# Another order of VectorE's work between two convolutions, and a later start of ScalarE's interleaved units

**Profiler page.** How to read it: one execution, slowest core, us unless ns; L and a number is a source line. 1 busy time by engine, 2 the same in 40 slices (tenths; PEclk the granted TensorE clock), 3 DMA queues, 4 the chain that set the end, 5 groups by cost and what they waited for, 6 DMA issues and landing times.

```text
span 3446.7 us, 55128 instructions
## 1 busy us (share of the span) xinstructions
PE 3136.2 (91%) x19742; PEld 2583.1 (75%) x19742; DVE 2542.3 (74%) x2989; ACT 2345.0 (68%) x3745; POOL 209.0 (6%) x376
## 2 busy tenths in 40 slices
PE   4648999899998999989998999989999899999998
PEld 2347778778797787876877787977878768887877
DVE  7967978689677897689776896868966888853040
ACT  3446877568676687657776586765877668765654
POOL 1001000100011000110000100010001100011001
PEclk9879999999999999999999999999999999999999
DMA  5354312823056321652227331472315622161002
GB/s 154 129 181 120 103 67 58 232 85 113 32 133 182 98 92 25 188 147 82 78 36 227 109 108 53 95 206 88 111 27 155 173 91 78 34 197 56 1 4 39
DMA packets 89062, 360.63 MB, mean 105 GB/s; under 512 B 15072, under 2 KB 15216, under 8 KB 88656
## 3 DMA queue, kind: packets, MB, share of 16 engines
q1 hardware_dynamic: 65600, 270.63, 24.2%
q0 software_dynamic: 23184, 86.33, 11.6%
HBM read 198.83 MB, written 150.99 MB: 101 GB/s over the span
## 4 chain that ended last, share of the span: by engine, by line
PE 49%; DVE 17%; issue 15%; DMA 9%; ACT 9%; POOL 0%; DVEq 0%; SPq 0%; ACTq 0%; POOLq 0%
PE banks L1139 10%; PE banks L1140 10%; DVE feat L847 9%; PE banks L1167 6%; DMA accs<-acc 5%; PE banks L1157 4%; PE banks L1231 4%; PE banks L1149 3%; DMA feat<-feats_d 3%; PE banks L1173 3%; PE banks L1174 3%; PE banks L1187 2%; DMA res<-in_x 2%; ACT ring L526 2%; DVE feat L1003 1%
## 5 line engine op out<-in xcount | busy, mean ns | idle before, releaser
L847 DVE SCALAR_TENSOR_TENSOR feat<-xin,wt,feat 128x1152 f32<-128x1152 f32 x1116 | 1502.4, 1410 | 25.1 <-ACT feat L578 23.2
L1139 PE MATMUL banks<-e_hi,wp_a 128*96 128x384 f32 x1728 | 617.7, 358 | 137.8 <-DVE x L949 79.8
L1140 PE MATMUL banks<-e_lo,wp_b 128*96 128x384 f32 x1728 | 612.4, 355 | 0.0
L1139 PE MATMUL banks<-e_hi,a_a 128*96 128x384 f32 (+1 forms) x1728 | 588.2, 341 | 0.0
L1140 PE MATMUL banks<-e_lo,a_b 128*96 128x384 f32 x1584 | 536.9, 339 | 0.0
L526 ACT ACTIVATE ring<-e_hi 32x777 fp32r<-32x777 f32 x552 | 470.0, 851 | 6.5
L1139 PEld LDWEIGHTS banks<-e_hi,wp_a 128*96 128x96 f32 x1728 | 298.8, 173 | 183.5 <-issue 124.9
L1167 PEld LDWEIGHTS banks<-mats,z 96*96 96x96 f32 x3072 | 314.9, 179 | 75.8 <-issue 46.1
L1167 PE MATMUL banks<-mats,z 96*96 96x96 f32 x3072 | 317.7, 262 | 20.8 <-ACT z L619 20.8
L1140 PEld LDWEIGHTS banks<-e_lo,wp_b 128*96 128x96 f32 x1728 | 299.4, 173 | 30.1
L1139 PEld LDWEIGHTS banks<-e_hi,a_a 128*96 128x96 f32 (+1 forms) x1728 | 279.5, 162 | 28.4 <-issue 1.2
(11 more groups left out here) (169 smaller groups left out, 5033.1 us busy)
## 6 DMA issues: line engine op xcount, KB each, us to landing
feats_d<-feat SPq DMA_DIRECT2D x160, 576.0 KB, 2.9
feat<-feats_d SPq DMA_DIRECT2D x160, 576.0 KB, 6.0
xin<-in_xp SPq DMA_DIRECT2D x48, 688.5 KB, 6.3
feat<-in_x SPq DMA_DIRECT2D x64, 432.0 KB, 5.4
res<-in_x POOLq DMA_DIRECT2D x96, 288.0 KB, 4.1
out<-x POOLq DMA_DIRECT2D x96, 288.0 KB, 3.2
out<-res POOLq DMA_DIRECT2D x96, 288.0 KB, 4.4
xin<-in_xp SPq DMA_DIRECT2D x48, 229.5 KB, 6.8
```

The lines of the kernel that those rows point to most:

```text
L847: dve.scalar_tensor_tensor(out=dst, in0=src, scalar=wt[:, third(ch), d * KT + k:d * KT + k + 1], in1=dst, op0=ALU.mult, op1=ALU.add).then_ ...
L1139: pe.matmul(dst, w_a[0:lanes, t, :], rows(e_hi, a0, n, dx, lanes), start=(t == CENTRE_FIRST[0]), stop=False)
L1140: pe.matmul(dst, (w_a if lanes == C else w_b)[0:lanes, t, :], rows(e_lo, a0, n, dx, lanes), start=False, stop=False)
```

**Old kernel.**

- time before, median of 3 runs (lowest to highest): 3445.56 us (3445.18 to 3446.71)
- the profiled execution's own time, and its span: 3448.3 us, 3446.7 us
- TensorE matmul, busy: 3136.2 us, 91%
- VectorE, busy: 2542.3 us, 74%
- ScalarE, busy: 2345.0 us, 68%
- DMA over the span: 360.63 MB, mean 105 GB/s
- load of a stored map chunk, `feat<-feats_d` x160: 576.0 KB, 6.0 us from issue to landing
- load of a chunk of x for its statistics, `feat<-in_x` x64: 432.0 KB, 5.4 us
- load of a residual slice, `res<-in_x` x96: 288.0 KB, 4.1 us
- granted TensorE clock, mean: 0.954 of full speed

**Task.**

```python
def _gn(v, G=32, eps=1e-05):      # mean and variance over 3 channels x 96 x 96 pixels
    ...
# L0: four depthwise convolutions of 7 taps (row, column, two diagonals)
feats = jnp.stack([feat_h, feat_v, feat_d45, feat_d135], axis=1)
context = jnp.mean(feats * feats, axis=(3, 4)).reshape(x.shape[0], -1)
hid = jax.nn.leaky_relu(context @ w_att1.T, negative_slope=0.2)
attn = (hid @ w_att2.T).reshape(x.shape[0], 4, DIM)
attn = jax.nn.softmax(attn, axis=1)[..., None, None]
feat_geom = jnp.sum(attn * feats, axis=1)
return lax.conv_general_dilated(feat_geom, w_proj, (1, 1), ((1, 1), (1, 1)), ...)   # 3 x 3
# L1: two attentions over the pixels, one with a 2-D Fourier transform, then a 3 x 3 convolution
...
x = x + _L0_conv_ref(_gn(x), ...)
x = x + _L1_conv_ref(_gn(x), ...)
```

**Change tried.** The first residual sum moves from behind chunk 3's low part to behind chunk 4's; the last chunks have one sum each. The three hooks between x's statistics (before: two) lie behind pieces 8, 16 and 21 (before: 12 and 21), and the low parts of the two spare chunks follow the second and third of them, where they stood ahead of all statistics. For the last image, which has no successor, two sums go ahead of these low parts. The number of sums ahead of the group norm of x stays five. ScalarE's first interleaved unit starts at eviction 12 of the attention's row stage, where it was 5, and the six after it, 17 evictions apart, move with it.

```diff
-UNIT_USES, UNIT_AT = 17, AT_ROWS + 5
+UNIT_USES, UNIT_AT = 17, AT_ROWS + 12
 assert UNIT_AT + (LEAD - 2) * UNIT_USES <= AT_E
-SUMS_AFTER = (0, 0, 0, 1, 1, 1)
-GN_AT = sum(SUMS_AFTER) + 2
+SUMS_AFTER = (0, 0, 0, 0, 1, 1)
+STAT_HOOKS = (7, 15, 20)
+GN_AT = sum(SUMS_AFTER) + len(STAT_HOOKS)
...
-            def start(b, between=lambda: None):
+            def start(b, between=lambda: None, spare_low=lambda t: None):
 
                 for n in range(XSTATS):
                     x_stats(b, n, n + 1)
-                    if n in (XSTATS // 2 - 1, XSTATS - XSTAT - 1):
+                    if n in STAT_HOOKS:
                         between()
+                        if n != STAT_HOOKS[0]:
+                            spare_low(STAT_HOOKS.index(n) - 1)
...
-                    for t in range(NSPARE):
-                        fg_low(b, NCH + t)
                     if more:
-                        start(b + 1, sums)
+                        start(b + 1, sums, lambda t: fg_low(b, NCH + t))
+                    else:
+                        sums()
+                        sums()
+                        for t in range(NSPARE):
+                            fg_low(b, NCH + t)
                     while done[0] < NG:
                         sums()
```

**Forecast.** VectorE was taken to set the pace in the L0 convolution. Seven transitions at 8 + 1 us and 2 us in the last image made 65 us off 3445.6, less 5 us for unlike images: 3385 us, range 3352 to 3430.

**After the run.** The kernel now needs 3.0% less time.

The change made the kernel faster: 3340.53 us median (3335.43 to 3347.01, 4 runs) against 3445.37 us (3444.25 to 3446.71, 4 runs), ratio 0.9697 with a 95% interval of 0.9676 to 0.9717. The profiled execution took 3344.48 us.

The account below looks back on a forecast made before the run.

Parts of the forecast that it names:

- its side: Whole kernel: faster by over 0.2%, chance 0.85; within 0.2% 0.08; slower 0.07.
- 7 times 8 us: Seven transitions: the sum behind x's group norm, and the convolution's end with it, some 8 us sooner each.
- 2 us for the last image: Last image: 2 us gained, counted besides the seven transitions.
- The 5 us that it took off for unlike images: Whole kernel: 5 us subtracted from the 65 us gain because images differ.
- VectorE stands still 13.0 us per transition, of which about 8 come back: L0 convolution: VectorE's waits of 6.58, 2.25 and 4.16 us come from its order; some 8 us return.
- The forecast limit of about 10 us: Group norm of x: at most about 10 us sooner, with TensorE needing about 7.4 us a group.
- loads would take some back: Chunk 4's maps and x's chunks, DMA 6.0 and 5.4 us each: some wait turns into waits for loads.
- The implied split of these 13.0 us: Transition: 6.58 us ahead of the first sum, 2.25 and 4.16 us ahead of the spare low parts, added up.
- The later units are worth 1 us per image: ScalarE's later units: remove part of its 8.0 us of waits for taps, counted as 1 us.
- VectorE then gets its tap 0 later: ScalarE's later units: a later tap 0 for VectorE, the reason given for counting only 1 us.
- The rival: Loads become the limit, late first sums idle TensorE, later tap 0 stops VectorE: 3460 us; slower in all 0.07.

**Why the prediction was too small, though its side was right.**

The change does two things: it reorders VectorE's work in the transition between two images (chunk 4's products ahead of the first residual sum, the low parts of the two spare chunks between the statistics of the next image), and it starts ScalarE's interleaved units (tap 0 and the squares of the next image, laid between ScalarE's evictions of the attention) seven evictions later. It was measured at 105 us (3445.37 to 3340.53 us, ratio 0.9697, interval 0.9676 to 0.9717); 60 us were forecast, with 3352 us as the lower end.

**The main cause.** The greater part is the transition. With VectorE's order alone the kernel took 3373.3 us against 3446.4 (73 us): the stretch from softmax to the group norm of x1 fell from 149.4 to 139.5 us per image. VectorE had stood still for 13.0 us there, in one image, in front of things that were not ready, while it had statistics and products that were, and TensorE waited for its residual sums (79.8 us over the kernel). The rest is ScalarE: with the later units alone the kernel took 3396.8 us (50 us), the attention stretch falling from 156.7 to 149.8 us. In both stretches a part of the gain is TensorE's clock, for which the prediction had no term: over the whole kernel its matmuls were busy 45.6 us less and it idled 58.2 us less; per transition it idled 8.8 us instead of 15.4, and the same matmuls took 130.0 us instead of 134.0.

**The sum, term by term.** For the order it had 7 times 8 us and 2 us for the last image, 58 us, and 73 were measured; for the later units 7 us, and 33 were measured on top of the order. The 5 us that it took off for unlike images, no run shows.

**"VectorE stands still 13.0 us per transition, of which about 8 come back": right in mechanism, a little small.** The sum behind the group norm of x came on average 9.9 us sooner (98.8 to 88.9 us behind the softmax), and the transition as a whole 10.6 us. The forecast limit of about 10 us, from TensorE's pace of 7.4 us per group, was near what was reached: the five groups behind the first sum took 36.7 us, 7.3 us each, and the first sum came 3.1 us later, as forecast. That loads would take some back was right in kind: VectorE's waits for chunks of x rose from 17.5 to 29.6 us in all, and the DMA moved 256 to 267 GB/s in the stretch up to the group norm of x, where it had moved 229 to 234.

**The implied split of these 13.0 us was wrong.** The prediction added the three waits as if each had its own worth. The largest one, 6.58 us in front of the first sum, was worth little alone: with the first sum moved and the low parts left, the kernel took 3441.1 us, 5 us less (interval of the ratio 0.9976 to 1.0003). With only the low parts moved it took 3399.1 us, 46 us less. The low parts stood in a row with twelve statistics between the third and the fourth sum, 16.6 us apart, and TensorE, with two buffers, could not go on meanwhile; moved, the distance is 9.9 us and TensorE's waits for sums fall from 79.8 to 13.6 us. Only then do the 6.58 us count: the moved sum, with the third hook between the statistics, adds 26 us (3399.1 to 3373.3). TensorE then waits 29.0 us instead of 58.4 for rows that ScalarE packs and 17.8 us instead of 47.8 for statistics of the group norms, though 63.6 us instead of 13.6 for sums. That ScalarE can pack chunks 4 and 5 sooner is thus one of two reasons, and no run separates them. Part of the 26 us is again the clock: per middle image the transition has 1.5 us less idle time of TensorE and 1.7 us less matmul time, the attention 1.4 us less matmul time.

**"The later units are worth 1 us per image": the term that failed.** Seven images at 1 us is 7 us; alone they gave 50 us, on top of the new order 33 us (3373.3 to 3340.5). Three things were missed.

1. The wait was costed as an average. Of the 8.0 us of waits for taps in one image, the one that mattered was 3.0 us, at one place: behind it stood the last evictions of the attention's row stage, and TensorE idled 2.96 us there in the same image.
2. Behind that gap the granted clock was 0.51 for 5.5 us, and the prediction had no clock in its sum. The Trainium skill, page "TensorE: Matmul & The Clock Gate", section "What's actually happening", says that the clock has two levels and is chosen by how busy the array has lately been; the windows agree, with 0.51 and 1.00. With the gap filled by idle matmuls the clock stayed at 1.00, though the kernel got only 7 us faster (3439.2 us, ratio 0.9963 to 0.9983).
3. So the clock alone is worth little as long as ScalarE is held up. With the early units ScalarE was ahead of VectorE's taps and was held to their pace: when TensorE was made faster there, ScalarE waited in front of four squares instead of one (4.8 us instead of 3.0), and the end of the middle stage moved by less than 1 us. With the units seven evictions later these waits are gone and that end moved by 6 us (101.5 to 95.7 us behind the row maximum). Of the 6.9 us by which the attention became shorter then, 2.5 us were idle time of TensorE and 4.5 us shorter matmul time; so shorter matmul time, at a higher clock, is more than half of what the later units gave once ScalarE was free, while the clock without that gave 7 of 50 us.

**"VectorE then gets its tap 0 later": a cost that did not come.** In the traced image after the change, VectorE ran 89 taps in a row for 118 us without a wait in the attention; it still waited 12.5 us for TensorE behind them.

**The halves do not add up.** 73 and 50 us would be 123; 105 were measured. The missing 18 us are found in the attention stretch: 149.8 us with the later units alone, 154.9 with the order alone, 156.7 before, so 148.0 if they added, but 151.3 with both, 3.3 us more in each of six images, 20 us. The idle time of TensorE there does add up (6.3 us before, 6.4 with the order alone, 3.8 with the later units alone, 3.8 with both); its matmul time does not (150.4, 148.5, 145.9 and 147.5 us, where 144.0 would add up). The difference is thus the clock, told in the last section; why it fell out that way is open, and each of these figures is of one execution.

**The rival** (loads as the limit, late first sums, a later tap 0; 3460 us) showed its parts but not its sum: the first sum did come some 3 us later, and with the sum moved alone TensorE's waits for sums rose from 79.8 to 116.5 us. It was the low parts' move that paid for it: with both, these waits were 63.6 us.

**What to carry to other kernels.**

In this kernel, waits of an engine in a row were not worth their sum (5 and 46 us each alone, 73 together): look for the longest distance between two of the results that the next engine is waiting for, and first move out of it what waits, then the rest. Where one in-order engine does both urgent evictions and work that depends on a slower partner, place each piece behind the moment at which its input is there by the trace; a piece that comes a few microseconds too soon holds up all the evictions behind it and then ties the engine to the partner's pace. Cost such a wait where it stands, with the idle gap and the low clock that it causes on TensorE, and not by its share of a mean.

**What the runs showed of the hardware that was not expected.**

The granted clock did not follow from the length of the idle time alone. Near the end of the attention's middle stage TensorE waits three times for ScalarE, for 0.24, 0.21 and 1.36 us, in the kernel after and in the one with the later units alone, with 3.19 us busy out of 5 in both. Windows of the kernel after, columns as above:

```profile
1611.00:1616.00 5.00, 3.19 (x31) 2.66 (x30) 5.00 (x5) 4.70 (x9) 0.00 (x0) 0.91 0.00 0
1616.00:1621.00 5.00, 5.00 (x33) 5.00 (x33) 5.00 (x5) 2.27 (x4) 0.00 (x0) 0.50 0.35 145
1621.00:1626.00 5.00, 5.00 (x34) 3.77 (x33) 5.00 (x5) 3.19 (x7) 0.00 (x0) 0.91 0.99 277
```

The same windows with the later units alone:

```profile
1640.10:1645.10 5.00, 3.19 (x32) 2.67 (x31) 5.00 (x5) 4.65 (x9) 0.00 (x0) 1.00 0.00 0
1645.10:1650.10 5.00, 5.00 (x41) 4.95 (x40) 5.00 (x5) 2.78 (x6) 0.00 (x0) 0.66 0.36 147
1650.10:1655.10 5.00, 5.00 (x40) 3.77 (x39) 5.00 (x5) 3.82 (x9) 0.00 (x0) 1.00 0.97 275
```

The same gaps cost 3.4 us of full clock in one (5 us times 0.09, 0.50 and 0.09) and 1.7 us in the other (5 us times 0.34). The attention stretch of these two images differs by 1.3 us (152.1 and 150.8 us). The same happens inside one execution. In the next image of the kernel after, TensorE has the same three waits (0.24, 0.21 and 1.36 us), and the clock does not fall:

```profile
2000.40:2005.40 5.00, 3.19 (x32) 2.66 (x31) 5.00 (x5) 4.74 (x9) 0.00 (x0) 1.00 0.00 0
2005.40:2010.40 5.00, 4.93 (x46) 4.12 (x46) 5.00 (x4) 3.03 (x6) 0.00 (x0) 1.00 0.35 142
2010.40:2015.40 5.00, 5.00 (x41) 3.87 (x40) 5.00 (x5) 4.56 (x10) 0.00 (x0) 1.00 1.01 277
```

The attention of that image took 149.5 us, that of the image before it 152.1 us. The Trainium skill, page "TensorE: Matmul & The Clock Gate", section "What's actually happening", says that the activity monitor runs on its own time, so that the same kernel can show slow stretches of different length; these rows agree with that, but no run here shows the monitor itself.
